# Router logits in three 16-bit parts on four column groups, 512-column matmuls in the experts' second layer, and an earlier routing chain

**Trace summary.** The page is one execution under the profiler, slowest core; times in us unless marked ns, Lnnn a source line. Parts: engine busy times, 40 slices in busy tenths (PEclk is TensorE's granted clock), DMA queues, the critical chain, the costliest instruction groups (busy, mean ns, idle before and its releaser), DMA issues. The chain is left out here.

```text
span 3493.3 us, 50877 instructions
## 1 busy us (share of the span) xinstructions
PE 3327.7 (95%) x17587; PEld 2804.3 (80%) x17587; DVE 1830.8 (52%) x4119; ACT 1017.6 (29%) x1813; POOL 493.6 (14%) x382
## 2 busy tenths in 40 slices
PE   8888599999999999999999999997999999999988
PEld 6767578787887878788787887875999999999876
DVE  6861254455545445554544555454666656665432
ACT  3562323233232323323233232322222222222211
POOL 3900100000000000000000000002334432343110
PEclk9999799999999999999999999998999999999987
DMA  4469502011021211102121111203211222111498
GB/s 126 138 173 247 169 24 51 25 45 30 25 50 25 50 25 40 35 25 50 25 50 25 36 39 25 50 13 94 66 61 54 78 78 79 54 50 55 104 274 247
DMA packets 242499, 253.67 MB, mean 73 GB/s; under 512 B 82018, under 2 KB 207924, under 8 KB 240356
## 3 DMA queue, kind: packets, MB, share of 16 engines
q1 hardware_dynamic: 224374, 243.67, 25.1%
q10 hardware_dynamic: 17950, 8.46, 0.8%
q0 software_dynamic: 80, 0.26, 0.0%
HBM read 146.18 MB, written 106.17 MB: 72 GB/s over the span
## 5 line engine op out<-in xcount | busy, mean ns | idle before, releaser
L86 PE MATMUL ps_m<-a_hi,w_hi 128*128 128x504 f32 x2048 | 808.1, 395 | 20.2 <-DVE w_lo L834 20.2
L88 PE MATMUL ps_m<-a_hi,w_lo 128*128 128x504 f32 x2048 | 796.8, 389 | 0.0
L87 PE MATMUL ps_m<-a_lo,w_hi 128*128 128x504 f32 x2048 | 795.9, 389 | 0.0
L960 ACT ACTIVATE relu<-ps_m,rb 128x504 f32<-128x504 f32 x512 | 349.0, 682 | 1192.6 <-PE ps_m L88 1192.6
L1076 DVE CAST a_hi<-relu 128x504 fp32r<-128x504 f32 x512 | 221.6, 433 | 783.9 <-ACT relu L960 777.2
L86 PEld LDWEIGHTS ps_m<-a_hi,w_hi 128*128 128x128 f32 x2048 | 385.6, 188 | 102.5 <-DVE w_lo L834 20.6
L88 PEld LDWEIGHTS ps_m<-a_hi,w_lo 128*128 128x128 f32 x2048 | 385.3, 188 | 80.6
L1448 POOL CAST d_x_hi<-d_rows 128x512 fp32r<-128x512 f32 (+1 forms) x78 | 102.1, 1336 | 2451.5 <-DVE d_x_lo L1530 1985.6
L87 PEld LDWEIGHTS ps_m<-a_lo,w_hi 128*128 128x128 f32 x2048 | 385.7, 188 | 75.5
L1490 ACT ACTIVATE d_relu<-ps_d,d_b 128x512 f32<-128x512 f32 (+1 forms) x320 | 213.7, 668 | 627.6 <-PE ps_d L88 524.0
L1078 DVE TENSOR_TENSOR a_lo<-relu,a_hi 128x504 fp32r<-128x504 f32 x512 | 350.1, 684 | 17.6
(11 more groups left out here) (241 smaller groups left out, 4490.8 us busy)
## 6 DMA issues: line engine op xcount, KB each, us to landing
rows_scratch<-rows SPq DMA_DIRECT2D x32, 608.0 KB, 7.7
slots_scratch<-d_out SPq DMA_DIRECT2D x152, 128.0 KB, 1.7
d_rows<-rows_scratch SPq DMA_DIRECT2D x7, 2432.0 KB, 8.7
w_raw<-in_L_ffn_eW SPq DMA_DIRECT2D x16, 1024.0 KB, 8.0
e_slots<-slots_scratch SPq DMA_DIRECT2D x64, 256.0 KB
h_scratch<-xn SPq DMA_DIRECT2D x64, 252.0 KB
rows_in<-kern_scratch SPq DMA_DIRECT2D x32, 504.0 KB
c_h<-h_scratch SPq DMA_DIRECT2D x32, 504.0 KB
```

Source lines behind the costliest of these rows:

```text
L86: pe.matmul(out, w_hi, x_hi, start=start, stop=False)
L87: pe.matmul(out, w_hi, x_lo, start=False, stop=False)
L88: return pe.matmul(out, w_lo, x_hi, start=False, stop=stop)
L960: act.activation(relu[:, t % RELU], ps_m[t % MM][:, 0:GT], ACT.Relu, bias=bias[:, t:t + 1]).then_inc(relu_done, 1)
```

**Timings so far.**

| | before |
|---|---|
| median of 3 runs | 3490.53 us |
| the profiled execution's own time | 3495.11 us |
| its span in the trace | 3493.3 us |
| TensorE (PE) busy, matmuls | 3327.7 us (95%), 17587 |
| VectorE (DVE) busy | 1830.8 us (52%) |
| ScalarE (ACT) busy | 1017.6 us (29%) |
| GpSimd (POOL) busy | 493.6 us (14%) |

**Reference program.**

```python
h = jax.nn.relu(x @ rW1 + rb1)            # 256 -> 1024
h = jax.nn.relu(h @ rW2 + rb2)            # 1024 -> 1024
scales = jax.nn.softmax(h @ rW3 + rb3, axis=-1)   # 1024 -> 8
topk_scales, topk_experts = jax.lax.top_k(scales, k)
...
hh = jax.nn.relu(jnp.einsum('ebnc,ech->ebnh', dispatched, eW1) + eb1[:, None, None, :])
eout = jnp.einsum('ebnh,ehc->ebnc', hh, eW2) + eb2[:, None, None, :]
...
out = jnp.sum(topk_scales[..., None] * gathered, axis=2)
```

**Change tried.** Three parts are changed. (1) Logits: the relu of layer two and the third weight matrix are split into three 16-bit (bf16) parts instead of a high and a low f32r part. The weights' three parts and a zero block stand side by side as 32 columns, and the eight chunks of 1024 features are computed four at a time, each into its own 32 partitions of the output; `fold` then sums the 16 pieces of 8 logits in a matmul that stands in the place of the transpose. (2) Order: the logits of group g - 1 stand after four of the eight tiles of layer one, their transposition after the eighth, the positions after two tiles of layer two. (3) Experts: the high and low parts of the second weight matrix lie side by side, so that the high activations meet both in one matmul of 512 columns; VectorE adds the two halves of the result. Some buffers change places for it.

```diff
         x2_rest = sb("x2_rest", [T, GB, C])
-        rows = sb("rows", [P, CC, E, GB, CAP])
+        w["w3"] = sb("w3", [P, HC, 32], BF16)
+        w3_rest = sb("w3_rest", [P, HC, E])
+        fold = sb("fold", [P, E])
+        key = sb("key", [T, GB, E])
+        w["rb1"], w["rb2"], w["rb3"] = (sb(n, [P, size]) for n, size in (("rb1", HC), ("rb2", HC), ("rb3", E)))
         onehot = sb("onehot", [T, GB * E, CAP], BF16)
-        logT = sb("logT", [2 * E, GT])
+        logT = sb("logT", [P, GT])
...
-        a2_hi = moving("a2_hi", HC, side="right")
-        a2_lo = moving("a2_lo", HC, side="right")
-        w["w3"] = sb("w3", [P, HC, 2 * E], F32R, side="right")
+        a2_part = [moving(f"a2_part{n}", HC, BF16, side="right") for n in range(3)]
+        a2_rest = moving("a2_rest", 2, F32, side="right")
+        rows = sb("rows", [P, CC, E, GB, CAP], side="right")
...
-        logit_ps = ps_r[0:T, 0:GB * 2 * E].rearrange("p (b e) -> p b e", b=GB)
-        pos_ps = ps_r[0:T, GB * 2 * E:GB * 3 * E]
+        logit_ps = ps_r[0:T, 0:GB * E].rearrange("p (b e) -> p b e", b=GB)
+        pos_ps = ps_r[0:T, GB * E:GB * 2 * E]
...
             def copy_logT(g):
                 wait(act, logT_done, g + 1)
-                act.copy(logT[:], ps_l[0:2 * E, 0:GT]).then_inc(logT_copied, 1)
+                act.copy(logT[:], ps_l[:, 0:GT]).then_inc(logT_copied, 1)
...
                 if route:
-                    relus(g, 0, range(NT))
+                    relus(g, 0, range(4))
                     copy_logT(g - 1)
+                    relus(g, 0, range(4, NT))
+                    exps(g - 1)
...
-                relus(g, 1, [0])
-                if route:
-                    exps(g - 1)
-                relus(g, 1, [1, 2, 3])
+                relus(g, 1, range(4))
...
             def splits(g, layer, tiles):
-                hi, lo = (a1_hi, a1_lo) if layer == 0 else (a2_hi, a2_lo)
                 for t in tiles:
                     n = g * TILES + layer * NT + t
                     dve.wait_ge(relu_done, n + 1)
                     if layer == 1 and t == 0:
 
                         wait(dve, logT_done, g)
-                    dve.tensor_copy(hi[:, t], relu[:, t % RELU]).then_inc(hi_ready, 1)
-                    dve.wait_ge(hi_ready, n + 1)
-                    dve.tensor_tensor(lo[:, t], relu[:, t % RELU], hi[:, t].bitcast(F32), ALU.subtract)\
-                       .then_inc(lo_ready, 1)
+                    if layer == 0:
+                        dve.tensor_copy(a1_hi[:, t], relu[:, t % RELU]).then_inc(hi_ready, 1)
+                        dve.wait_ge(hi_ready, n + 1)
+                        dve.tensor_tensor(a1_lo[:, t], relu[:, t % RELU], a1_hi[:, t].bitcast(F32), ALU.subtract)\
+                           .then_inc(lo_ready, 1)
+                    else:
+                        m = g * NT + t + 1
+                        rest = a2_rest[:, t % 2]
+                        dve.tensor_copy(a2_part[0][:, t], relu[:, t % RELU]).then_inc(hi_ready, 1)
+                        dve.wait_ge(hi_ready, n + 1)
+                        dve.tensor_tensor(rest, relu[:, t % RELU], a2_part[0][:, t], ALU.subtract)\
+                           .then_inc(a2_rest_ready, 1)
+                        dve.wait_ge(a2_rest_ready, m)
+                        dve.tensor_copy(a2_part[1][:, t], rest).then_inc(a2_mid_ready, 1)
+                        dve.wait_ge(a2_mid_ready, m)
+                        dve.tensor_tensor(a2_part[2][:, t], rest, a2_part[1][:, t], ALU.subtract).then_inc(lo_ready, 1)
...
-                ch.step(dve.tensor_tensor(logit[:], logit_ps[:, :, 0:E], bias, ALU.add))
-                ch.step(dve.tensor_tensor(logit[:], logit_ps[:, :, E:2 * E], logit[:], ALU.add))
+                ch.step(dve.tensor_tensor(logit[:], logit_ps, bias, ALU.add))
...
-                    dve.wait_ge(w2_ready, HC)
-                    dve.wait_ge(hi_done, HC + 2)
-                    dve.tensor_tensor(w["w3"][:, :, E:2 * E], raw3[:], w["w3"][:, :, 0:E].bitcast(F32), ALU.subtract)\
-                       .then_inc(w3_ready, 1)
                     dve.wait_ge(consts_ready, 4)
-                splits(g, 1, [0])
+                    dve.wait_ge(small_in, 64)
+                    ch = Chain(dve, w3_chain)
+                    w3 = [w["w3"][:, :, n * E:(n + 1) * E] for n in range(4)]
+                    ch.step(dve.memset(w3[3], 0.0))
+                    ch.step(dve.tensor_copy(w3[0], raw3[:]))
+                    ch.step(dve.tensor_tensor(w3_rest[:], raw3[:], w3[0], ALU.subtract))
+                    ch.step(dve.tensor_copy(w3[1], w3_rest[:]))
+                    ch.step(dve.tensor_tensor(w3[2], w3_rest[:], w3[1], ALU.subtract))
+                    dve.reduce_sum(fold[:], w["ident"][:].rearrange("p (n e) -> p e n", e=E), AX).then_inc(w3_ready, 1)
                 if route:
                     choose(g - 1)
-                splits(g, 1, [1])
+                splits(g, 1, [0])
                 if prep:
                     stats_of(g + 1)
-                splits(g, 1, [2])
+                splits(g, 1, [1])
                 if route:
                     slots(g - 1)
-                splits(g, 1, [3])
+                splits(g, 1, [2, 3])
                 rest_of_x2(g)
...
-                for k in range(HC):
-                    pe.matmul(ps_l[0:2 * E, 0:GT], w["w3"][:, k, :], a2_hi[:, k], start=(k == 0), stop=False)
-                    last = pe.matmul(ps_l[0:E, 0:GT], w["w3"][:, k, 0:E], a2_lo[:, k], start=False, stop=(k == HC - 1))
+                for i in range(HC // 4):
+                    for part in range(3):
+                        for j in range(4):
+                            k = 4 * i + j
+                            last = pe.matmul(ps_l[32 * j:32 * (j + 1), 0:GT], w["w3"][:, k, :], a2_part[part][:, k],
+                                             start=(i == 0 and part == 0), stop=(i == HC // 4 - 1 and part == 2))
                 last.then_inc(logT_done, 1)
 
             def transpose_logits(g):
                 wait(pe, logT_copied, g + 1)
                 wait_apart(pe, onehot_ready, g, passed_pe)
                 for b in range(GB):
-                    last = pe.transpose(ps_r[0:T, b * 2 * E:(b + 1) * 2 * E], logT[:, b * T:(b + 1) * T],
-                                        w["ident"][0:2 * E, 0:2 * E])
+                    last = pe.matmul(ps_r[0:T, b * E:(b + 1) * E], logT[:, b * T:(b + 1) * T], fold[:],
+                                     start=True, stop=True)
                 last.then_inc(logit_done, 1)
...
             def turn(g, route=True, prep=True):
-                layer(g, 0, range(NT))
+                layer(g, 0, range(4))
                 if route:
                     logits(g - 1)
+                layer(g, 0, range(4, NT))
+                if route:
+                    transpose_logits(g - 1)
                 else:
 
                     pe.wait_ge(w2_ready, HC)
                     pe.wait_ge(consts_ready, 4)
-                layer(g, 1, [0])
-                if route:
-                    transpose_logits(g - 1)
-                layer(g, 1, [1, 2])
+                layer(g, 1, [0, 1])
                 if route:
                     positions(g - 1)
-                layer(g, 1, [3])
+                layer(g, 1, [2, 3])
                 if route:
                     gather(g - 1)
                 layer(g, 1, [4, 5])
...
-        "w2_hi": [sb(f"d_w2_hi{q}", [P, HC, C], F32R) for q in range(2)],
-        "w2_lo": [sb(f"d_w2_lo{q}", [P, HC, C], F32R) for q in range(2)],
+        "w2": [sb(f"d_w2{q}", [P, HC, 2, C], F32R) for q in range(2)],
...
-                    dve.tensor_tensor(out[:, r], ps_o[r][:, 0:C], b2[:, q], ALU.add).then_inc(out_ready, 1)
+                    dve.tensor_tensor(out[:, r], ps_o[r][:, C:2 * C], b2[:, q], ALU.add).then_inc(low_added, 1)
+                    wait(dve, low_added, e * CAP + j * SPT + r + 1)
+                    dve.tensor_tensor(out[:, r], ps_o[r][:, 0:C], out[:, r], ALU.add).then_inc(out_ready, 1)
...
                     for k in range(HC):
-                        last = matmul3(pe, ps_o[r][:, 0:C], a_hi[s][:, k, rows_at], a_lo[s][:, k, rows_at],
-                                       w2_hi[q][:, k], w2_lo[q][:, k], k == 0, k == HC - 1)
+                        pe.matmul(ps_o[r][:, 0:2 * C], a_hi[s][:, k, rows_at],
+                                  w2[q][:, k].rearrange("p h c -> p (h c)"), start=(k == 0), stop=(k == HC - 1))
+                        last = pe.matmul(ps_o[r][:, 0:C], a_lo[s][:, k, rows_at], w2_hi[q][:, k], start=False,
+                                         stop=(k == HC - 1), skip_group_check=True)
```

More of the change, by code:

```diff
@@ L754, in phase_router @@
         xT_lo = moving("xT_lo", CC)
-        a2_hi = moving("a2_hi", HC, side="right")
-        a2_lo = moving("a2_lo", HC, side="right")
-        w["w3"] = sb("w3", [P, HC, 2 * E], F32R, side="right")
+        a2_part = [moving(f"a2_part{n}", HC, BF16, side="right") for n in range(3)]
```

(28 more changed lines are left out.)

**Effect.** The edit saved 1.6% of the run time.

The changed kernel takes 3431.15 us (median of 4 runs, 3425.80 to 3438.37) against 3490.16 us for the kernel before (now the median of 4 runs); the ratio is 0.9835 with a 95% interval of 0.9813 to 0.9857, that is 50 to 65 us. It is faster by 59 us, and the predicted range of 3408 to 3470 us holds the time. The two profiled executions (spans 3493.3 and 3425.8 us) lie 67.5 us apart.

A forecast was written before the change was run, and what follows sets the result against it. The prediction took TensorE to bound router and experts; 3490 us less 65 (logits) and 18 (experts) plus 22 (f32 sum and arrangement changes) gave about 3430 us, range 3408 to 3470 us.

The forecast's parts named there:

- TensorE sets the pace in both stages: Router and experts: TensorE busy for the whole of 100 us, VectorE 50 to 62 us, so only time taken from TensorE's stream counts.
- Logits: from 3.6 to 1.6 us a group: Router: 16 matmuls at 0.229 us become 24 issued at 0.065 us, four bands streaming at once; saves 65 us.
- The strongest way to the other side: Router logits: four bands run one after another, 5.5 us a group, 61 us more, about 3555 us; slower given 0.12.
- Against it 0.7 us a group: Router: transposes become f32 matmuls on 128 rows and TensorE changes arrangement twice a group; an allowance costing 22 us.
- Experts: 0.015 us less for each chunk of each slot: Experts' layer two: three 0.120 us matmuls become one of 0.225 and one of 0.120, 1,216 times; saves 18 us.
- The routing chain has two tiles: Router: 48 steps or 10.8 us of matmuls stand before each wait of the routing chain, so no new wait expected.
- The sum: Whole kernel: 3490 - 65 - 18 + 22, about 3430 us.

**Why the prediction was right.**

The main cause of the gain is that four narrow logits matmuls stream through TensorE at once, each into its own band of 32 output partitions. The logits took 3.65 us of TensorE's time in a group of four sequences before and 1.59 us after, 66 us over 32 groups. With the same 24 matmuls written into one band they took 5.42 us and the kernel 3562.07 us, slower than before the change (ratio 1.0203); with two bands 2.87 us and 3478.47 us; with four 1.59 us and 3431.15 us. All three are 0.33 us at the ends and 24, 12 or 6 steps of 0.21 us: a matmul's step stays the same, and the number of bands divides the count of steps.

Point by point:

- *TensorE sets the pace in both stages, so only its stream counts.* Right: it is busy for the whole of 100 us in either stage before and after, although VectorE's share rose from 50 to 68 us in the router and from 62 to 73 us in the experts.
- *Logits: from 3.6 to 1.6 us a group, 65 us.* Right in size (3.65 to 1.59 us, 66 us), wrong in what sets it. The prediction took the pace from issue, 24 steps of 0.065 us one after another. In the trace four matmuls start within 0.02 us of each other, and the next four 0.21 us later. (The Trainium skill, TensorEngine Tiling (Array Packing), Key Properties, has such tiles multiply in parallel, and the trace agrees.) So issue is not the limit; six steps of 0.21 us are, 1.27 us instead of the 1.6 us predicted. The 0.065 us had been read from 16-bit matmuls of 152 columns, and 152 columns at the pace of 504 columns in 0.212 us take 0.064 us, an estimate: that step was most likely the columns' own time and no cost of issue. The 1.59 us came out because 0.33 us at the ends, which the prediction had under another term, stand beside the 1.27 us.
- *The strongest way to the other side: bands that run one after another, 5.5 us a group, 3555 us.* The mechanism did not occur, and its price was right: with one band the block took 5.42 us and the kernel 3562 us. The Trainium skill, TensorEngine Tiling (Array Packing), Theoretical Speedup, gives up to four times for dimensions of at most 32. Here 5.42 us became 1.59 us, 3.4 times, because the 0.33 us at the ends do not shrink.
- *Against it 0.7 us a group for the f32 sum over bands and two changes of arrangement, 22 us.* Right in size: the sum takes 0.89 us of the stream where the transposes took 0.55 us, 0.34 us more, and with the 0.33 us at the ends of the narrow matmuls, which the old logits did not have, that makes 0.67 us a group, 21 us. That the 0.33 us are spent on the changes of arrangement is not shown.
- *Experts: 0.015 us less for each chunk of each slot, 18 us.* Too much: a wide and a narrow matmul take 0.351 us where three narrow ones take 0.360 us, 10 us for 1,216 of them. The step that was mis-sized is the pair's: it was put together from steps of pure streams (0.225 + 0.120 us). The experts' stage shortened by 12.0 us from before to after, and became 14.5 us longer when this part alone was put back (865.0 to 869.0 us in the three profiled kernels with narrow matmuls, 854.5 to 854.9 us in the five with the pair). The 2 to 4 us over the steps' 10 lie in single waits of TensorE in the stage (3.8 us before, 1.7 us after, 4.0 us with this part put back) and, with this part put back, in a stretch behind two such waits at a granted clock of 0.50 (1.2 GHz).
- *The routing chain has two tiles, 10.8 us of matmuls, before each of its waits, so no new wait.* Right in what came of it for the kernel as changed. The 10.8 us do not hold for the first wait: between the logits and the sum over bands stand four layer-one tiles, 24 steps, 5.2 us (1510.69 to 1515.91 us), which was enough too. And the prediction gave the new order no price, though it has one. Each layer-two tile costs VectorE 1.1 us more. In the old order three such tiles stood between the logits and the gathering of the tokens, which multiplies with the one-hot table of chosen slots that VectorE makes; that chain had 1.1 us to spare before the change (table ready at 1507.32 us, gathering from 1508.46 us). With the old order put back in the changed kernel TensorE waited 1.5 us for this table in each of 31 groups, 47.5 us, and the kernel took 3478.39 us. The new order alone, in the kernel before, changed nothing (3494.10 us, ratio 1.0003). So the move earns nothing by itself and keeps 47 us of what the logits earn.
- *The sum.* 65 and 18 less 22 made 61 us. The traces give 53 us in the router and 12 us in the experts, 65 us; another 2.7 us of the 67.5 us between the two profiled executions come from the unchanged combine stage. The medians lie 59 us apart. That the forecast lies within 2 us of the median is partly luck: the logits' steps were put 0.34 us a group or 11 us too high and the gain of the experts 6 us too high, which offset each other in part, and the combine stage alone moves by up to 11 us from execution to execution.

**What to carry to other kernels.**

Where a matmul has 32 or fewer stationary columns, split the contraction over four bands of output partitions and send neighbours to different bands: here, with 16-bit operands and 504 columns, four bands were worth a factor of 3.4 over one in TensorE's stream, and grouping by band gave away 1.3 us of the 2.1 us saved over the old logits. Before lengthening work on an engine that is not the bottleneck, measure the slack of each chain that passes through it to the bottleneck (here 1.1 us), and move the chain's start first if the slack is smaller than what is added. Price a sequence of mixed shapes from a mixed sequence, not from the steps of pure ones. Before calling a short step the cost of issue, compare it with its columns at the pace of a longer matmul.

**What the runs showed of the hardware that was not expected.**

- Bands overlap even when their matmuls are not sent alternately. Six in a row into each of four bands took 2.91 us and not the 5.42 us of one band. Their 24 starts are four series of six, 0.21 us a step, each series begun 0.44 us after the one before. This fits a TensorE that goes on to the next band while three matmuls of the held-up band are still to start; how it holds them was not measured.
- The f32 sum over bands on fewer rows takes longer: 1.18 us of the stream on 32 or 64 rows, 0.89 us on 128, with the same count of matmuls and columns. Of the 0.29 us, 0.10 us lie ahead of its first matmul (0.33 us after the start before it instead of 0.23 us). The cause was not sought.
- A 512-column matmul followed by a 256-column one costs about 4 ns more than the two steps taken from pure streams (0.351 against 0.227 and 0.120 us). The cause was not sought.
